# Two passes of two batches through the experts, with the routers inside other work

**Trace summary.** How to read it: one execution, slowest core, us unless ns; L and a number is a source line. 1 busy time by engine, 2 the same in 40 slices (tenths; PEclk the granted TensorE clock), 3 DMA queues, 4 the chain that set the end, 5 groups by cost and what they waited for, 6 DMA issues and landing times.

```text
span 1231.6 us, 27644 instructions
## 1 busy us (share of the span) xinstructions
PE 1049.3 (85%) x10264; PEld 902.7 (73%) x10264; DVE 789.8 (64%) x2303; ACT 662.6 (54%) x1572; POOL 611.7 (50%) x659
## 2 busy tenths in 40 slices
PE   1488998999998899999899999995206999999996
PEld 1356886788786788788678877864106999999996
DVE  2556669777868767867877786664682555555551
ACT  0245665666555567656466656662104555666650
POOL 4036654666654567555466655661303344444433
PEclk9689999999999999999999999998557999999999
DMA  7223321223431114331231232111204443444522
GB/s 167 63 60 66 76 55 40 62 61 63 106 86 40 40 41 94 77 89 41 47 72 41 64 81 66 41 40 47 77 3 122 95 94 71 113 115 111 120 27 26
DMA packets 71964, 86.13 MB, mean 70 GB/s; under 512 B 16870, under 2 KB 67126, under 8 KB 71846
## 3 DMA queue, kind: packets, MB, share of 16 engines
q1 hardware_dynamic: 53040, 64.01, 20.1%
q0 software_dynamic: 10576, 17.13, 7.6%
q10 hardware_dynamic: 8230, 3.42, 1.6%
HBM read 33.89 MB, written 12.73 MB: 38 GB/s over the span
## 4 chain that ended last, share of the span: by engine, by line
PE 70%; DVE 19%; DMA 4%; issue 3%; ACT 2%; POOL 1%; SPq 1%; POOLq 0%; ACTq 0%; DVEq 0%
PE pj_b L527 20%; PE y_b L1613 11%; PE h_b L1613 11%; PE mx_b L555 4%; PE st_b L573 4%; PE st_b L575 4%; DVE mx_b L1049 3%; PE o_b L599 3%; PE o_b L603 3%; PE o_b L601 3%; DMA img<-in_x 2%; DVE mx L1052 2%; PE tr_b L614 2%; PE st_b L578 1%; DVE top_i L1793 1%
## 5 line engine op out<-in xcount | busy, mean ns | idle before, releaser
L503 POOL TENSOR_TENSOR p_lo<-p,p_hi 128x512 f16<-128x512 f32 (+1 forms) x384 | 394.4, 1039 | 318.7 <-ACT p_hi L884 315.7
L883 ACT ACTIVATE p<-st_b 128x512 f32<-128x512 f32 (+1 forms) x384 | 207.7, 541 | 142.5 <-PE o_b L603 68.9
L884 ACT ACTIVATE p_hi<-st_b 128x512 f16<-128x512 f32 (+1 forms) x384 | 208.3, 542 | 0.0
L1049 DVE CUSTOM_DVE_ANT_0 mx_b<-mx_b,mask_q 128x128 f32<-128x128 f32 (+3 forms) x384 | 164.1, 467 | 23.3 <-PE mx_b L555 23.2
L575 PE MATMUL st_b<-query_max,key_max 65*128 65x512 f16 (+3 forms) x512 | 156.2, 311 | 0.0
L573 PE MATMUL st_b<-query_both,key_both 128*128 128x512 f16 (+3 forms) x512 | 150.2, 312 | 5.5 <-DMA query_max<-m_row 4.7
L599 PE MATMUL o_b<-v_hi,p_hi 128*128 128x65 f16 x1344 | 142.5, 197 | 3.3 <-DVE heads_out L1074 1.7
L555 PE MATMUL mx_b<-key_both,query_both 128*128 128x512 f16 (+3 forms) x512 | 127.5, 316 | 18.2 <-DVE mx L1049 8.6
L601 PE MATMUL o_b<-v_lo,p_hi 128*128 128x64 f16 x1344 | 141.9, 195 | 0.0
L603 PE MATMUL o_b<-v_hi,p_lo 128*128 128x65 f16 x1344 | 141.9, 196 | 0.0
L599 PEld LDWEIGHTS o_b<-v_hi,p_hi 128*128 128x128 f16 x1344 | 125.0, 99 | 21.9 <-issue 6.7
(11 more groups left out here) (168 smaller groups left out, 2816.7 us busy)
## 6 DMA issues: line engine op xcount, KB each, us to landing
w_raw<-in_L_ffn_w SPq DMA_DIRECT2D x16, 1024.0 KB, 6.5
query_both<-cut_q_hi SPq DMA_DIRECT2D x128, 96.0 KB, 2.2
query_max<-cut_q_lo SPq DMA_DIRECT2D x64, 96.0 KB, 2.2
key_both<-cut_k_hi SPq DMA_DIRECT2D x64, 96.0 KB, 2.2
key_both<-cut_k_lo SPq DMA_DIRECT2D x64, 96.0 KB, 2.2
key_max<-cut_k_hi SPq DMA_DIRECT2D x64, 96.0 KB, 2.2
ffn_rows<-xn SPq DMA_DIRECT2D x4, 768.0 KB, 4.1
out<-h_even SPq DMA_DIRECT2D x2, 768.0 KB, 5.1
```

What stands on the lines that cost most here:

```text
L503: pool.tensor_tensor(p_lo[:, hd, at:at + w], p32[:, e % RING32, 0:w], p_hi[:, hd, at:at + w], ALU.subtract).then_inc(p_lo_done, 1)
L883: act.activation(p32[:, e % RING32, 0:w], st_b[:, i % 2, 0:w], ACT.Exp, scale=SCALE)
L884: act.activation(p_hi[:, hd, at:at + w], st_b[:, i % 2, 0:w], ACT.Exp, scale=SCALE).then_inc(st_free, 1)
L1049: r = dve.tensor_tensor_reduce(scores, scores, mask_q[:, 512 - w:512], 1.0, MASKED, ALU.add, ALU.max, mx[:, hd, col:col + 1])
```

**Old kernel.**

| quantity | before |
|---|---|
| median of 3 runs | 1231.2 us (1230.81 to 1234.55) |
| the profiled execution's own time | 1233.39 us |
| its span | 1231.6 us |
| PE / DVE / ACT / POOL busy, share of span | 85% / 64% / 54% / 50% |
| PE busy in 60 to 840 us | 728.7 of 780 us, granted clock 0.98 |
| PE busy in 840 to 870 us | 16.9 of 30 us, granted clock 0.67 |
| PE busy in 870 to 930 us | 1.2 of 60 us, granted clock 0.50 |
| PE busy in 950 to 1231 us | 270.6 of 281 us, granted clock 0.99 |
| DMA in 950 to 1231 us | 85 GB/s, 39% of the DMA engines |

**Task.**

```python
h = tok(x, tok_W, gamma)                        # patches of 8x8, projection, layernorm
h = concatenate([h, txt], axis=1)               # 4 batches x 768 tokens x 256
h = h + attn(layernorm(h), ...)                 # causal, 16 heads of 64, gated
h = h + ffn(layernorm(h), gate_w, w1, w2)

def ffn(x, gate_w, w1, w2):                     # B, T, C = 4, 768, 256; 8 experts; hidden 1024
    cap = int(2.0 * T / E)                      # 192
    probs_et = transpose(softmax(x @ gate_w), (0, 2, 1))
    top_p, top_idx = top_k(probs_et, cap)       # per batch and expert: the 192 best tokens
    xin = take_along_axis(x[:, None], top_idx[..., None], axis=2)
    y = gelu(xin @ w1) @ w2 * top_p[..., None]  # per expert its own w1 (256x1024), w2 (1024x256)
    return zeros.at[b_idx, top_idx].add(y)
```

**Patch.** The experts become 16 jobs: pass 0 takes the tokens of batches 0 and 1 through all 8 experts, pass 1 those of batches 2 and 3, each job one expert with 384 tokens. There is one block now, and the buffers of the experts are laid over those of the attention that are free by then. The top-k of pass 0 (32 half rows) is spread in single steps over pairs 22 to 30 of the attention, that of pass 1 over jobs 2 to 6. The first layer of job 0 runs between the last output projections, and the router of batch 3 between jobs 0 to 3. The weights of an expert are loaded and cut once in each pass, in pieces of 512 columns (before: 256); of the four low parts of a unit, GpSimd cuts two and VectorE two up to unit 16, after that VectorE cuts all four. Gelu's fp32 result stays in its PSUM bank, where VectorE reads it (before: an SBUF buffer). The weighting of the second layer's output goes from VectorE to ScalarE. The router's probabilities are turned in one transpose of 48 rows instead of six.

The diff, cut, without the change of indentation:

```diff
+    TOP_AT = {22: (0, 5), 23: (5, 6), 24: (5, 5), 25: (5, 6), 26: (4, 5), 27: (5, 6), 28: (4, 5), 29: (7, 0),
+              30: (5, 0)}
+    TOP_JOB = {2: (6, 8), 3: (8, 8), 4: (8, 8), 5: (8, 8), 6: (8, 3)}
...
+        h_b = [mx_b[:, 0], mx_b[:, 1], st_b[:, 0], st_b[:, 1]]
...
+        def unit(layer, j):
+            if layer == 1:
+                return max(2 * j - 1, 0)
+            return min(2 * j + 2, 2 * JOBS - 1)
+        def on_pool(u):
+            return 2 if u <= 2 * E else 0
...
+        def load_weights(eng, layer, j, half):
+            u, e = unit(layer, j), j % E
+            slot = 2 * (u % 2) + half
+            if u >= 2:
+                if on_pool(u - 2):
+                    eng.wait_ge(w_lo_pool, POOL_LOW[u - 1])
+                if half or not on_pool(u - 2):
+                    eng.wait_ge(w_lo_dve, DVE_LOW[u - 2] + W_CUTS // 2 if not half else DVE_LOW[u - 1])
...
+        def cut_low(eng, layer, j, i, done):
+            raw, cols = raw_cut(layer, j, i)
+            hi, lo = (w1s if layer == 1 else w2s)[j % 2]
+            eng.wait_ge(w_cut_hi, W_CUTS * unit(layer, j) + i + 1)
+            eng.tensor_tensor(lo[:, cols], raw, hi[:, cols], ALU.subtract).then_inc(done, 1)
...
@@ gpsimd, after the pairs
+                for j in range(JOBS):
+                    if 2 <= j + 2 < JOBS and j not in (E - 2, E - 1):
+                        fetch_rows(j + 2)
+                    if j > 0:
+                        scatter_rows(j - 1)
+                    if j + 2 < JOBS:
+                        cuts_low(1, j + 2)
+                    if j + 1 < JOBS:
+                        cuts_low(2, j + 1)
+                    if j == E - 2:
+                        fetch_rows(E)
+                        fetch_rows(E + 1)
...
@@ tensor, after the pairs
+                first_layer(0, (0, 1))
                     turn_outputs(NP - 1, 0)
+                first_layer(0, (2,))
                     turn_outputs(NP - 1, 1)
-                    for k in range(NT // 2):
-                        project_out(B * COUPLES - 1, k)
+                first_layer(0, (3, 4))
+                project_out(OUT_LAST, 0)
...
+                first_layer(1, range(HC))
+                turn_rows(2, 0)
+                second_layer(0, 0)
+                last_x2(0)
...
+                for j in range(2, JOBS):
+                    if j == E - 1:
                         for t in range(TH):
+                            second_layer(j, t)
+                        turn_rows(j + 1, 0)
+                        turn_rows(j + 1, 1)
+                        first_layer(j + 1, (0, 1))
...
+                        continue
+                    more = j + 2 < JOBS and j != E - 2
+                    if j + 1 < JOBS:
+                        first_layer(j + 1, range(HC))
+                    if more:
+                        turn_rows(j + 2, 0)
+                    second_layer(j, 0)
+                    if more:
+                        turn_rows(j + 2, 1)
+                    second_layer(j, 1)
+                    second_layer(j, 2)
...
@@ scalar
+                def gelu(j, k):
...
+                    bank = h_b[i % H_CREDIT][:, 0:HALF]
+                    act.activation(hT[j % 2][0][:, k, :], bank, ACT.Gelu)
+                    act.activation(bank, bank, ACT.Gelu).then_inc(h_act, 1)
+                def weigh_rows(j, t):
...
+                    act.wait_ge(y_full, i + 1)
+                    act.activation(ys[j % 2][:, t, :], pj_b[:, i % 2, 0:D], ACT.Copy,
+                                   scale=picks[g][:, j % E, 0, t:t + 1]).then_inc(y_ready, 1)
...
@@ vector
+                def top_step(g, k):
...
+                    if k < PICKED:
+                        i, op = k // 3, k % 3
...
+                            dve.max(halves[:, 0, eight], now[:]).then_inc(pick, 1)
...
+                            dve.max_index(top_i[:, eight], halves[:, 0, eight], now[:]).then_inc(pick, 1)
...
+                            dve.match_replace(then[:], halves[:, 0, eight], now[:], -1.0).then_inc(pick, 1)
...
+                def hidden_lo(j, k):
+                    i = HC * j + k
+                    dve.wait_ge(h_act, i + 1)
+                    dve.tensor_tensor(hT[j % 2][1][:, k, :], h_b[i % H_CREDIT][:, 0:HALF], hT[j % 2][0][:, k, :],
+                                      ALU.subtract).then_inc(h_lo_done, 1)
```

More of the change, by code:

```diff
@@ L162, in fusion_block_kernel @@
         p_stored = sem("p_stored")
[L163 removed]
+        rows_in = [sem(f"rows_in_{g}") for g in range(PASSES)]
         pick = sem("pick")
@@ new lines, in fusion_block_kernel, with sb, over @@
+        W_CUTS = 4
+        WCOLS = 512
+        OUT_LAST = B * COUPLES - 1
+        SIZE = {F32: 4, F32R: 4, U32: 4, F16: 2, BF16: 2}
+        start, end = {}, [-(-nc.sbuf_base // 32) * 32]
+        def sb(name, shape, dt):
+            cols = SIZE[dt]
+            for d in shape[1:]:
+                cols *= d
+            start[name] = end[0]
+            end[0] += -(-cols // 32) * 32
+            return nc.alloc_sbuf_tensor_at(name, shape, dt, offset=start[name])
+        def over(name, shape, dt, first, after=0):
+            return nc.alloc_sbuf_tensor_at(name, shape, dt, offset=start[first] + after)
@@ new lines, in fusion_block_kernel @@
+        cut = [[sb(f"cut_{w}_{s}", [P, N], F16) for s in ("hi", "lo")] for w in "qk"]
+        wo = [sb(f"wo_{s}", [P, PAIRS, D], F32R) for s in ("hi", "lo")]
+        aT = [sb(f"aT_{s}", [P, 2, N], F32R) for s in ("hi", "lo")]
+        stage = sb("stage", [P, DC * VCOLS], F32)
+        nw = sb("nw", [P, DC], F32)
+        gw = sb("gw", [P, DC, E], F32)
+        ident_b = sb("ident_b", [P, P], BF16)
+        mask_q = sb("mask_q", [P, 512], BF16)
+        mask_k = sb("mask_k", [P, P], BF16)
+        xn = sb("xn", [P, NT, D], F32)
@@ new lines, in fusion_block_kernel @@
+        R = PER_PASS * E
+        row_u = sb("row_u", [2 * R, 3], U32)
+        row_base = sb("row_base", [2 * R, 4], F32)
+        picks = [sb(f"picks_{g}", [P, E, 2, TH], F32) for g in range(PASSES)]
+        ids = [sb(f"ids_{g}", [P, E, TH], U32) for g in range(PASSES)]
+        top_bytes = 4 * HALF
+        router = [over(f"router_{i}", [2 * R, HALF], F32, "img", top_bytes * i) for i in range(2)]
+        halves = over("halves", [2 * R, 2, CAP], F32, "img", top_bytes * 2)
+        second = over("second", [R, 2, CAP], F32, "img", top_bytes * 3)
@@ new lines, in fusion_block_kernel @@
+        best = over("best", [R, 2, CAP], F32, "img", top_bytes * 4)
+        keep = over("keep", [R, 2, CAP], F32, "img", top_bytes * 5)
+        top_i = over("top_i", [2 * R, CAP], U32, "img", top_bytes * 6)
+        w_bytes = 4 * DC * HID
+        row_bytes = 4 * TH * D
+        h_bytes = 4 * HC * HALF
+        w_raw = over("w_raw", [P, 4, DC * HID // 2], F32, "wq_raw")
+        w1s = [[over(f"w1_{u}_{s}", [P, DC * HID], F32R, home, w_bytes * i) for i, s in enumerate(("hi", "lo"))]
+               for u, home in enumerate(("wv_hi", "wp0_hi"))]
@@ new lines, in fusion_block_kernel @@
+        w2s = [[over(f"w2_{u}_{s}", [P, HC * D], F32R, home, w_bytes * i) for i, s in enumerate(("hi", "lo"))]
+               for u, home in enumerate(("wo_hi", "v_hi"))]
+        rows = [over("rows_0", [P, TH, D], F32, "wp0_hi", 2 * w_bytes), over("rows_1", [P, TH, D], F32, "h_even")]
+        gT = [[over(f"gT{u}_{s}", [P, DC, HALF], F32R, home, after + row_bytes * i)
+               for i, s in enumerate(("hi", "lo"))]
+              for u, (home, after) in enumerate((("cut_q_hi", 0), ("v_hi", 2 * w_bytes)))]
@@ new lines, in fusion_block_kernel, with ps @@
+        hT = [[over(f"hT_{u}_{s}", [P, HC, HALF], F32R, home, after + h_bytes * i)
+               for i, s in enumerate(("hi", "lo"))]
+              for u, (home, after) in enumerate((("key_both", 0),
+                                                 ("v_hi", 2 * w_bytes + 2 * row_bytes)))]
+        ys = [over(f"ys_{u}", [P, TH, D], F32, "aT_hi", row_bytes * u) for u in range(2)]
+        h_odd = stage[:, 0:NT * D].rearrange("p (t d) -> p t d", t=NT)
+        h_of = [h_even, h_odd]
+        def ps(name, shape):
+            return top.enter_context(nc.psum_tensor(name, shape, F32))
@@ new lines, in out_couple, with routed, coming, pj_numbers @@
+        def out_couple(n):
+            return (n - 3) // 2 if n % 2 == 1 and n >= 3 else None
+        def routed(n, p):
+            return n // PAIRS - 1 if n % PAIRS == p and n >= PAIRS else None
+        def coming(n, p):
+            return n // PAIRS + 1 if n % PAIRS == p and n < NP - PAIRS else None
+        def pj_numbers():
+            number, taken = {}, {}
+            def fill(key, act):
+                number[key] = len(number)
+                if act:
+                    taken[key] = len(taken)
+            def proj(n):
+                for i in range(4):
+                    fill(("proj", n, i), True)
+            def values(n, slot):
+                for b, i in values_at(n, slot):
+                    fill(("v", b, i), True)
```

(327 more changed lines are left out.)

2629 lines of the change are left out of this document (1218 added, 1411 removed).

**Estimate beforehand.** TensorE was taken to bound attention and experts; if it never waited, about 1143 us. Adding 8 us of leak in the attention, 4 in the expert stage and 2 at the pass boundary gave 1157 us, range 1142 to 1177 us.

**Outcome.** Faster: a run takes 3.1% less time than it did.

| | before | after |
|---|---|---|
| median of four runs | 1231.0 us | 1192.8 us (1186.89 to 1196.32) |
| ratio | | 0.9688, 95% interval 0.9636 to 0.974 |
| span of the profiled execution | 1231.6 us | 1185.1 us |

The change makes the kernel about 38 us faster; 74 us were forecast, and the time lies 16 us above the range. The profiled execution after is the fastest of its four; the other three took 1192 to 1196 us and left no trace.

What follows compares the result with a forecast made beforehand.

Steps and rivals of the forecast that it cites:

- the sum: Whole kernel: 1143 us if TensorE never waited, plus 14 us of losses, gives 1157 us.
- a fifth of the top-k's 44 us: Attention: VectorE rises from 74% to some 92% over nine pairs, and 8 us of its top-k work leaks.
- First jobs: Start of the expert stage: the 14 us of losses held no separate term for these jobs.
- Pass boundary: Between passes: second, best, picks and gather take some 18 us behind six second-layer tiles of 3 us; 2 us lost.
- Jobs 2 to 5: Expert stage: per job 18 us of PE, about 16 of ScalarE, 17.5 of VectorE; both fit barely, 4 us lost.
- The rival of 1231 to 1236 us: Attention and pass 1: in-order VectorE shows 44 us in each, late weight loads add 5; slower given 0.03.

**Why the prediction was right on the direction and wrong on the size.**

The main cause of the measured gain is the one forecast. Before, the chain router, top-k and gather stood alone between attention and experts: in 838 to 938 us PE was busy 22 of 100 us. After, in the 100 us from 842 us on it was busy 84. Windows, first before, then after (us, then busy and count of PE, PEld, DVE, ACT, POOL; granted clock; DMA share; GB/s):

```profile
838.00:938.00 100.00, 22.23 (x160) 19.68 (x160) 56.66 (x176) 9.54 (x26) 20.00 (x32) 0.56 0.22 70
```

```profile
842.00:942.00 100.00, 84.08 (x612) 81.95 (x613) 59.58 (x140) 58.91 (x127) 50.52 (x40) 0.93 0.46 130
```

With only the top-k steps of pass 0 put back into one block the kernel took 1231.6 us in its one run, the time before the change: keeping the top-k out of TensorE's way is what the gain hangs on. That the two times are the same is chance, as PE then stood 52.9 us, some 9 us longer than the steps take, for transfers that SyncE held back. The kernel ran 38 us faster where 74 were forecast, since three other places gave back what the sum had as gained.

**Attention: a fifth of the top-k's 44 us was forecast to leak, 8 us.** This held. With the top-k steps of both passes made small (which leaves out the search) the last head came 7.2 us earlier; with them in one block, the pair ahead of the block came 10 us earlier. Not foreseen was a gain ahead of the steps: pair 20 ended 8.6 us earlier than before the change, most of it gained in pairs 10 to 20. Earlier routers are worked off there, and one transpose instead of six is the change there; that link is argued, not isolated. From pair 21 to the last head the kernel then lost 12 us against before; 5 of them stayed with the steps made small and belong to something else in the last pairs, where the first weights are cut. So the last head was only 3.9 us later than before (845.1 against 841.2 us).

**First jobs: the sum gave them no loss.** This step failed. SyncE starts transfers in the order of its program, and the load of a second layer's weights stood behind the store of the last router, for which SyncE waited 21.0 us. ScalarE waited for those weights, and PE was busy 8.8 of 15 us at 900 us. With the weight loads put ahead of the router's and the top-k's transfers PE was busy 14.2 of these 15 us, and the kernel took 1179.1 us instead of 1192.8.

**Pass boundary: 2 us were forecast, as some 18 us of transfers stand behind six second-layer tiles of 3 us.** This is the second step that failed. Jobs 6 to 8 (a job is one expert with 384 tokens, and job 8 is the first of pass 1) took 68.6 us, against 52.8 for three jobs at 17.6: 15.8 us lost. Of these 3.8 were the same queue: a weight load stood behind the transfers of the top-k's results, so the tiles that should cover the chain themselves waited. With the loads ahead, 12.0 us remain. There PE still waits for the gather (3.6 us in the longest case), and when it comes the first layer of job 8 has no second layer beside it: PE was busy 4.1 of 10.3 us, at a clock of 0.59 in that stretch. The transfers did take some 18 us; the forecast left out the restart behind them: transpose, high part and low part, 4.4 us from the landing of the rows to the first layer, and a first layer whose Gelu must be done before the next second layer. Making the top-k small took only 0.4 us off this place.

**Jobs 2 to 5: VectorE and ScalarE were forecast to fit barely, for 4 us.** The size was near (76.9 us against 70.4, so 6.5), the mechanism was wrong. VectorE was forecast busy 17.5 us of a job and ScalarE 16; they worked 16 and 13 of 19 us. With all of GpSimd's cuts moved to VectorE these jobs took 77.1 us, no longer than with them on GpSimd. With three top-k steps moved behind the low part of the turned rows they took 70.4 us, and the kernel 1181.8 us. It was a place in VectorE's order: three steps of about 0.6 us in front of a low part that PE waits up to 2.0 us for, once per job.

**The rival of 1231 to 1236 us** held that top-k steps on VectorE, which works in order, hold TensorE up wherever they stand, so that all 44 us show in the attention and again in pass 1. Order did matter, but 7 to 10 and 6.5 us showed.

With the loads ahead and the top-k small the kernel took 1163.6 us. That lies inside the forecast range, but the small top-k also takes away the leak and the loss of jobs 2 to 5, for which the sum had 8 and 4 us. Without these two terms the sum gives 1145 us, so some 18 us stay. The trace of that run shows 10 of them at the pass boundary (64.9 us, against 52.8 and the 2 forecast) and 4.6 in the first jobs, where PE stands until VectorE has made the low parts for the first second layer; the rest is open. A part of the median's miss is in no trace: three of four runs were 5 to 9 us slower than the one profiled. With the loads ahead the four runs lay within 1.4 us, but with the loads ahead and the top-k small within 8.4 us, so late weight loads do not account for this spread, and its cause stays open.

**What to carry to other kernels.**

When serial work is hidden under other work, list each in-order queue that the hidden work touches, the engine that starts the transfers too, and ask of each wait in it what stands behind it. Loads that depend only on free buffers go ahead of a round trip that waits for a result. A busy share well below one doesn't clear an engine: look for the one operation that another engine waits for, and move that ahead. At a boundary between passes count the restart of the pipeline as well as the transfers.

**What the runs showed of the hardware.**

A VectorE operation can stand until GpSimd is done with what it computes on SBUF. The normalisation of the last batch is six VectorE operations of 128x256. Timelines of the kernel before, of after and of the run without cuts on GpSimd (start us, us, engine, line, what):

```profile
857.32 2.03 DVE L1217 TENSOR_SCALAR xn<-stage,mv,rt 128x256 f32<-128x256 f32 x6
```

```profile
868.15 4.47 DVE L1683 TENSOR_SCALAR xn<-stage,mv,rt 128x256 f32<-128x256 f32 x6
```

```profile
878.31 2.02 DVE L1682 TENSOR_SCALAR xn<-stage,mv,rt 128x256 f32<-128x256 f32 x6
```

Only in the second do two cuts of GpSimd run at the same time (2.51 us from 868.33 us on). There the first of the six took 2.85 us and ended when the cuts had ended; the other five took 0.40 us each. PE then stood 4.5 us, until VectorE had made the low parts behind this group. How much of that the hold costs is not isolated: in the run without cuts on GpSimd the group took 2.02 us, and PE stood 5.5 us at the same place, since VectorE had four low parts to make there instead of two. In that run another operation was held: one on 128x2 elements, 160 ns in the median, took 4.52 us while four GpSimd low parts of the attention ran back to back:

```profile
829.10 4.48 POOL L670 TENSOR_TENSOR p_lo<-p,p_hi 128x512 f16<-128x512 f32 x4
```

```profile
829.09 4.52 DVE L1523 TENSOR_TENSOR mx<-mx 128x2 f32<-128x2 f32 x1
```

The Trainium skill, GPSIMD Engine Reference, section 1 "Specifications", says that GpSimd's SBUF interfaces are shared with VectorE, and that VectorE instructions with two SBUF inputs, or in a mode that uses both ports, contend with it. The 128x2 operation has two SBUF inputs, and this trace agrees; that a single tiny one can be held for four GpSimd operations is the 4.52 us shown here. For the normalisation, which has one tensor input, no run here shows the mode.
